# A three-layer embedding tower on one core: one more product tile split for GpSimd, loads issued in another order, gathers of the second batch moved, and reads of PSUM placed elsewhere

### What does this kernel compute?

```python
# B=1024 rows, F=39 fields, D=16; W0: (39*39,128), W1, W2: (39*64,128); all float32
e = stack([tbl_f[ids[:, f]] for f in range(39)], axis=1)            # (1024, 39, 16), gathered
h = e
for i, (W, b) in enumerate(((W0, b0), (W1, b1), (W2, b2))):
    z = einsum('bfd,bgd->bfgd', e, h)                               # outer products of fields
    cur = relu(einsum('bfgd,fgl->bld', z, W.reshape(39, -1, 128)) + b[None, :, None])
    if i != 2: h, direct = cur[:, :64], cur[:, 64:]
    else:      direct = cur
    outs.append(direct)
z = concatenate(outs, axis=1).sum(-1)                               # (1024, 256)
h = concatenate([z, dense_ctx], axis=1)                             # (1024, 272)
h = relu(h @ W_top1 + b_top1)                                       # 512 wide
h = relu(h @ W_top2 + b_top2)                                       # 256 wide
y = h @ W_top3                                                      # (1024, 1)
```

### What was edited?

- `KINDS`: unit 19 goes from F to G, so each round has 12 F, 10 G and 2 D units. In round 0 the G units below 16 are subtracted on VectorE instead.
- VectorE's subtraction follows its unit by 1 unit in rounds -3 and -2 and by 4 after that (before: by 2).
- The turn of a round moves from unit 1 to unit 3 (unit 8 in every fourth, "fresh", round); ScalarE's copy of it from unit 2 to unit 11 (14), the copy of the embeddings from unit 0 to 6, `take2` from unit 0 to 5.
- Layer 1 accumulates in `curM[0]` and layer 2 in `curM[1]` in every round (before: they alternate).
- SyncE issues `xq`, `xr` and `xs` loads interleaved by unit, in place of all `xs` first.
- GpSimd gathers 4 fields of the second batch at once, 22 after the signal `x_begun`, and 13 within round 0 (before: all 39 in a row ahead of round 0).

```diff
-KINDS = "GFGFDGFGFF" + "FGFGDFGFGF" + "FGFF"
+KINDS = "GFGFDGFGFF" + "FGFGDFGFGG" + "FGFF"
-LAG_SUB = 2
+LAST_AT = 5
@@ kind
-    return "D" if k == "G" and r < 0 else k
+    return "D" if k == "G" and (r < 0 or (r == 0 and u < 16)) else k
+def fresh(r):
+    return (r + 3) % PER_B == 0
+def turn_at(r):
+    return 8 if fresh(r) else 3
+def copy_at(r):
+    return 14 if fresh(r) else 11
+def lag(r):
+    return 1 if r < -1 else 4
+EARLY_FIELDS, BETWEEN = 4, 26
...
         def l0_bank(s):
-            return curM[0] if s == 1 else curY
+            return curM[1] if s == 1 else curY
@@ gpsimd
+                if r == 0:
+                    b, gathers = 1, list(range(BETWEEN, F))
-            for f in range(F):
+            for f in range(BETWEEN):
+                if f == EARLY_FIELDS:
+                    pool.wait_ge(x_begun, 1)
                 gather(f, 1, gathered[1])
@@ sync, round_
+                for u in range(A_END, UNITS):
+                    if u == copy_at(r) and t < STEPS:
+                        sp.wait_ge(xc_copied, t + 1 + LOOP * j)
...
+                        write_x(t + LOOP * j, t % 2)
+                    if u == A_END and t - 1 < STEPS:
...
+                        load_xq(t - 1 + LOOP * j, (t - 1) % 2)
+                    if u in (A_END + 3, A_END + 6, A_END + 9) and t - 1 < STEPS:
...
+                        load_xr(t - 1 + LOOP * j, (t - 1) % 2, (u - A_END) // 3 - 1)
+                    if u == copy_at(r) + 3 and t < STEPS:
...
+                            load_xs(t + LOOP * j, p)
@@ sync, opening: after load_xs(2, p)
+            sp.sem_inc(x_begun, 1)
@@ vector, round_
-                    if NUM[r, u] >= LAG_SUB:
-                        lo = ORDER[NUM[r, u] - LAG_SUB]
-                        if kind(*lo) == "D":
+                    for back in (1, 4):
+                        lo = ORDER[NUM[r, u] - back] if NUM[r, u] >= back else None
+                        if lo is not None and lag(lo[0]) == back and kind(*lo) == "D":
                             subtract(*lo, j)
@@ scalar, round_
-                    if u == 0 and r >= 1:
+                    if u == 6 and r >= 1 and fresh(r) and r <= STEPS - 4:
+                        copy_emb((r + 3) // PER_B, j)
+                    if u == LAST_AT and r >= 1:
                         take2(r - 1, j)
-                    if u == 0 and r >= 1 and (r + 3) % PER_B == 0 and r <= STEPS - 4:
-                        copy_emb((r + 3) // PER_B, j)
-                    if u == 2 and 0 <= r <= STEPS - 4:
+                    if u == copy_at(r) and 0 <= r <= STEPS - 4:
                         copy_xc(r + 3, j)
@@ tensor, round_
-                        if u == 0 and r >= 1:
-                            pe.wait_ge(read2, r + LOOP * j)
-                        contract(r, u, j, curM[r % 2], u == 0, u == A_END - 1)
-                        if u == 1 and 0 <= r <= STEPS - 4:
+                        if u == 0 and r >= 0:
+                            pe.wait_ge(read1, 7 * (r + 1) + RU * j)
+                        contract(r, u, j, curM[0], u == 0, u == A_END - 1)
+                        if u == turn_at(r) and 0 <= r <= STEPS - 4:
...
-                        if u == A_END:
-                            pe.wait_ge(read1, 7 * (r + 1) + RU * j)
-                        contract(r, u, j, curM[(r + 1) % 2], u == A_END, u == C_END - 1)
+                        if u == A_END and r == 0:
+                            pe.wait_ge(read0, 7 * 2)
+                        if u == A_END and r >= 1:
+                            pe.wait_ge(read2, r + LOOP * j)
+                        contract(r, u, j, curM[1], u == A_END, u == C_END - 1)
```

More of the change, by code:

```diff
@@ L227, in cin_tower @@
         xT_written = [sem(f"xT_written{i}") for i in range(2)]
+        x_begun = sem("x_begun")
         xs_loaded = [sem(f"xs_loaded{i}") for i in range(4)]
@@ L302, in round_ @@
                     load_ids(2 + 2 * j, 0)
-                if gathers and part == 0:
+                if gathers and r > 0 and part == 0:
                     pool.wait_ge(turned, 4 * (b - 1) + 8 * j)
@@ L310, in round_ @@
                         subtract(r, u, j)
-                    if gathers and n == 2 and part == 0:
+                    if gathers and r > 0 and n == 2 and part == 0:
                         pool.wait_ge(idx_loaded[b % 2], 16 * (b // 2) + 16 * j)
@@ L370, in round_ @@
                 t = r + 3
[L371 to L378, removed]
-                        sp.nop(nofuse=True)
[L380 to L387, removed]
-                        sp.nop(nofuse=True)
-                        load_xr(t + LOOP * j, t % 2, k)
+                for u in range(A_END, UNITS):
+                    if u == copy_at(r) and t < STEPS:
+                        sp.wait_ge(xc_copied, t + 1 + LOOP * j)
+                        sp.nop(nofuse=True)
+                        write_x(t + LOOP * j, t % 2)
+                    if u == A_END and t - 1 < STEPS:
+                        sp.wait_ge(z_ready, NUM[r, A_END] + 1 + ZU * j)
+                        sp.nop(nofuse=True)
+                        load_xq(t - 1 + LOOP * j, (t - 1) % 2)
+                    if u in (A_END + 3, A_END + 6, A_END + 9) and t - 1 < STEPS:
+                        sp.wait_ge(z_ready, NUM[r, u] + 1 + ZU * j)
+                        sp.nop(nofuse=True)
+                        load_xr(t - 1 + LOOP * j, (t - 1) % 2, (u - A_END) // 3 - 1)
+                    if u == copy_at(r) + 3 and t < STEPS:
+                        sp.wait_ge(xT_written[t % 2], 32 * (t // 2 + 1) + 16 * LOOP * j)
+                        sp.nop(nofuse=True)
+                        for p in range(4):
+                            sp.wait_ge(z_ready, NUM[r - 1, C_END + p] + 1 + ZU * j)
+                            sp.nop(nofuse=True)
+                            load_xs(t + LOOP * j, p)
             sp.dma_start(idx[0][:, :], ids[0:P, :]).then_inc(first_idx_loaded[0], 16)
@@ L715, in take1 @@
                         act.wait_ge(sumA, s - 1 + LOOP * j)
-                take(i, h2, curM[r % 2], bias1, read1, direct[s % 2][H:P, :])
+                take(i, h2, curM[0], bias1, read1, direct[s % 2][H:P, :])
             def take2(s, j):
@@ L721, in take2 @@
                     act.wait_ge(sumB, s - 1 + LOOP * j)
-                relu(last[s % 2][:, :], curM[(s + 1) % 2][:, :], bias2[:, :], read2)
+                relu(last[s % 2][:, :], curM[1][:, :], bias2[:, :], read2)
             def round_(r, j=0):
```

### What does the profiler show before the change?

How to read it: one execution, slowest core, us unless ns; L and a number is a source line. 1 busy time by engine, 2 the same in 40 slices (tenths; PEclk the granted TensorE clock), 3 DMA queues, 4 the chain that set the end, 5 groups by cost and what they waited for, 6 DMA issues and landing times.

```text
span 1312.9 us, 16444 instructions
## 1 busy us (share of the span) xinstructions
PE 1238.5 (94%) x3980; PEld 727.0 (55%) x3980; DVE 1043.5 (79%) x937; ACT 719.6 (55%) x903; POOL 1003.7 (76%) x605
## 2 busy tenths in 40 slices
PE   0189999999999999999999999999999999999999
PEld 0145665555556555555556555555565566655545
DVE  2078788988888889888888898888888988879831
ACT  1136555665565665655655656556556666556442
POOL 7786688988888889888888898888888965556621
PEclk9989999999999999999999999999999999999999
DMA  9297456666544456655545566655545556655100
GB/s 182 51 214 159 109 116 129 143 144 136 120 112 113 116 127 141 143 138 116 118 112 117 125 140 144 142 120 114 116 113 119 140 141 141 128 117 130 27 0 1
DMA packets 103455, 157.98 MB, mean 120 GB/s; under 512 B 20954, under 2 KB 33131, under 8 KB 103245
## 3 DMA queue, kind: packets, MB, share of 16 engines
q1 hardware_dynamic: 93179, 154.16, 51.3%
q0 software_dynamic: 10176, 2.70, 2.2%
HBM read 152.91 MB, written 6.19 MB: 121 GB/s over the span
## 4 chain that ended last, share of the span: by engine, by line
PE 56%; POOL 22%; issue 18%; DVE 2%; DMA 1%; ACT 1%; POOLq 0%; SPq 0%; DVEq 0%; ACTq 0%
PE curM L815 26%; POOL zl L291 13%; POOL emb L280 9%; PE curM L832 7%; PE curM L824 6%; PE curM L825 6%; PE curY L815 5%; PE h L910 1%; DVE z L528 1%; PE curY L832 1%; PE curY L825 1%; PE curY L824 1%; DMA xs<-xT 0%; PE curY L910 0%; PE xk L910 0%
## 5 line engine op out<-in xcount | busy, mean ns | idle before, releaser
L291 POOL TENSOR_TENSOR zl<-z,zh 128x1024 fp32r<-128x1024 f32 (+1 forms) x281 | 673.2, 2401 | 223.8 <-ACT zh L660 214.1
L528 DVE TENSOR_TENSOR z<-xr,h 128x1024 f32<-128x1024 f32 x576 | 668.4, 1211 | 18.9 <-PE curM L815 13.9
L815 PE MATMUL curM<-z,wf 128*128 128x512 f32 (+2 forms) x1290 | 583.6, 601 | 0.0
L660 ACT ACTIVATE zh<-z 128x1024 fp32r<-128x1024 f32 (+1 forms) x352 | 367.9, 1054 | 287.0 <-DVE z L528 247.2
L280 POOL DMA_INDIRECT emb<-in_tbl_dram,idx x312 | 326.3, 1046 | 67.9 <-issue 57.3
L824 PE MATMUL curM<-zh,wl 128*128 128x512 f32 (+1 forms) x642 | 345.6, 538 | 5.1 <-ACT zh L660 4.2
L815 PEld LDWEIGHTS curM<-z,wf 128*128 128x128 f32 (+2 forms) x1290 | 227.7, 189 | 211.7 <-issue 190.1
L581 DVE TENSOR_TENSOR zl<-z,zh 128x1024 fp32r<-128x1024 f32 (+1 forms) x71 | 136.3, 1920 | 163.6 <-ACT zh L660 162.7
L825 PE MATMUL curM<-zh,wh 128*128 128x512 f32 (+1 forms) x642 | 252.4, 393 | 0.0
L832 PE MATMUL curM<-zl,wh 128*128 128x512 f32 (+1 forms) x642 | 204.5, 400 | 4.8 <-POOL zl L291 2.5
L824 PEld LDWEIGHTS curM<-zh,wl 128*128 128x128 f32 (+1 forms) x642 | 121.8, 190 | 78.6 <-issue 49.6
(11 more groups left out here) (97 smaller groups left out, 354.8 us busy)
## 6 DMA issues: line engine op xcount, KB each, us to landing
xr<-xT SPq DMA_DIRECT2D x384, 192.0 KB, 6.1
xs<-xT SPq DMA_DIRECT2D x288, 156.0 KB
xq<-xT SPq DMA_DIRECT2D x64, 256.0 KB, 5.7
emb<-in_tbl_dram,idx POOLq DMA_INDIRECT x312
xs<-xT SPq DMA_DIRECT2D x64, 78.0 KB
xT<-xc SPq DMA_DIRECT2D x32, 78.0 KB
xr<-in_L_rec_W_dram SPq DMA_DIRECT2D x16, 144.0 KB, 6.9
xT<-xc SPq DMA_DIRECT2D x32, 40.0 KB
```

The lines of the kernel that those rows point to most:

```text
L291: nc.gpsimd.tensor_tensor(zl[0:n, SNUM[r, u] % NL, :], z[0:n, z_slot(r, u), :], zh[0:n, SNUM[r, u] % NH, :], ALU.subtract).then_inc(lo_poo ...
L528: return nc.vector.tensor_tensor(z[:, slot, :].rearrange("p (a n) -> p a n", a=2), x, h, ALU.mult)
L660: nc.scalar.activation(zh[0:n, SNUM[r, u] % NH, :], z[0:n, z_slot(r, u), :], ACT.Copy).then_inc(hi_ready, 1)
L815: mm = nc.tensor.matmul(cur[:, :], wf[rows, full_at(u), a, :], z[rows, z_slot(r, u), a * N:(a + 1) * N], start=start and i == 0, stop=stop ...
```

### How fast was the old version?

| what | value |
|---|---|
| median of three runs | 1315.13 us |
| the profiled execution: its time, its span | 1314.69 us, 1312.9 us |
| PE busy over the span | 1238.5 us (94%) |
| VectorE, ScalarE, GpSimd busy | 1043.5 (79%), 719.6 (55%), 1003.7 us (76%) |
| PE busy from 355 to 510 us | 154.29 of 155 us |
| GpSimd busy from 355 to 510 us | 132.35 of 155 us |
| start of the turn in round 0, in round 16 | 115.67 us, 713.67 us |
| granted clock from 60 to 80, 80 to 100, then from 100 us | 0.74, 0.83, 1.00 |
| first layer-0 product on VectorE | 63.33 us |
| PE starts layer 1 of round 0 | 110.85 us |

### Did it help?

Change in run time: +0.52%.

The changed kernel takes 1321.24 us (median of ten runs, 1319.04 to 1324.59) against 1314.33 us of the kernel before (ten runs): a ratio of 1.0052 with the interval [1.0038, 1.0066]. It is slower by about 7 us, where 1305.5 us was forecast. The profiled execution took 1327.91 us, 6.7 us over the median, so the single losses read from it are on the large side.

The account below looks back on a forecast made before the run. The prediction took TensorE to set the pace: 1315.1 - 9.6 (unit 19) + 1 (late GpSimd) - 1 (shorter lag) + 1 (extra subtractions) = 1306.5 us, leaned down to 1305.5, range 1300 to 1311 us.

Parts of the forecast that it names:

- The moved turns, copies, loads and banks can't shorten the steady rounds: Steady rounds, 355 to 510 us: TensorE busy 154.29 of 155 us, so only less work on TensorE shortens them.
- Unit 19 saves 0.30 us in each of 32 rounds: Steady rounds: a full unit (1.70 us) becomes a split one (1.40 us) on TensorE, saving 9.6 us if GpSimd keeps up.
- a late GpSimd: Allowance of 1 us added to the time for rounds in which GpSimd, 96% busy by the sum, still lags.
- ScalarE's wait before its copy goes away: ScalarE's 171.3 us of waiting, 5.7 us a round, nearly vanishes, so GpSimd can hold one more subtraction.
- The opening: Start of the kernel: first gathers to first `xs` load untouched; about 1 us gained and at most 1 us lost.
- the shorter lag: Opening: the first subtraction follows its unit sooner, giving back about 1 us of the 1.8 us TensorE waits.
- the extra subtractions: Round 0: six more subtractions on VectorE eat its lead but cost at most 1 us.
- The last 1 us taken off: Opening: less gathering beside the first loads, so the forecast leans from 1306.5 down to 1305.5 us.
- The strongest way to the other side: Gathering and fresh rounds: GpSimd lags and late loads stall VectorE, 0.5 us a round more, 1327 us; slower 0.06.
- GpSimd falling behind: In the 24 gathering rounds GpSimd, at 96% by the sum, can't keep up; part of the 1327 us case.
- late loads stalling VectorE in fresh rounds: Fresh rounds: `xs` loads issued at unit 14 to 17, needed at 20, hold VectorE; part of the 1327 us case.

### Why was the prediction wrong?

The main cause of the slowdown is one that the prediction never priced: VectorE's hardware loop jumps back while the DMA engines are still full of loads. The prediction's sum has no term for the moved loads. The change moves the loads of `xs` from the start of a round to its end, among those of `xr`, where the loop of eight rounds jumps. In the trace before, VectorE stood 0.73 us at the jump; after, it stood 7.42 and 8.15 us at the two jumps. With VectorE's loop written out and nothing else changed, the kernel took 1310.6 us in place of 1321.2. With the loop kept but jumping in front of unit 8, where no load is under way, the gaps were 0.87 and 0.53 us and the time 1312.1 us. By these two runs 9 to 11 us hang on it, and without it the change would have been faster than the kernel before (ratio 0.9971 and 0.9966).

That the jump waits for its instructions is inferred. The Trainium skill, "Runtime: NRT & Kernel Launch", section "Instruction fetch mechanics", says that a taken branch to code outside the instruction memory's window forces a DMA fetch before the engine can go on. The trace agrees with it as far as it goes: no packet of the instruction queues landed from 443.5 to 446 us, while loads held 98.3% of the DMA engines, six landed from 446 to 450.9 us, and VectorE went on at 450.93 us; whose packets they were it does not say. In the run with VectorE written out, ScalarE stood 4.70 us at its own jump at the same place.

Point by point:

- **"The moved turns, copies, loads and banks can't shorten the steady rounds, because TensorE is busy in 154.29 of 155 us."** This failed twice: the moves can shorten the rounds, and they can also cost, as at the jump. With unit 19 put back to full precision and all else as changed, four rounds without a jump took 147.4 to 147.6 us against 148.3 to 149.6 before, 0.5 us a round less up to round 24 and 0.2 us behind it. The matmul rows of before overlap, so short waits don't show as idle time. Over rounds 4 to 8 its weight loads waited eight times for GpSimd's `zl`, 3.2 us in all, and with unit 19 put back twice for a `zl`, 0.5 us (rows below). Busy at 99.5% was not proof that TensorE alone set the round. Over 24 rounds the gain is about 11 us, an estimate from these two figures. No run has the new order without the new opening, so that these waits are the whole of it is read from the rows and not shown.
- **"Unit 19 saves 0.30 us in each of 32 rounds, 9.6 us, less 1 us for a late GpSimd."** The size of the saving was right where nothing disturbs it: a plain round fell from 36.86 to 36.51 us. The allowance was mis-sized. Putting unit 19 back made the changed kernel about 5 us faster (1316.9 us), so the unit cost 5 us net and did not bring 9.6. GpSimd was 93% busy (138.2 of 149.2 us, rounds 12 to 16), and GpSimd was not alone. Over rounds 4 to 28 TensorE's weight loads waited 13.3 us for GpSimd's `zl` and 10.6 us for VectorE's; with unit 19 back these were 4.6 and 2.7 us. The prediction weighed GpSimd's time alone, but a subtraction of VectorE that begins while one of GpSimd runs ends about 1.1 us after it, and those of VectorE averaged 2.02 us in place of 1.75. How much of the 5 us hangs on each of the two engines is not shown.
- **"ScalarE's wait before its copy goes away, and so GpSimd will hold."** The wait did go, from 171.3 to 5.4 us, and it was needed: unit 19 alone on the kernel before took 1350.4 us, with rounds of 39 us.
- **"The opening: 1 us gained by the shorter lag, 1 us lost by the extra subtractions."** It cost more. With the opening put back (gathers, kinds and lag together) the kernel took 1318.4 us against about 1321.2, by the ratios to the kernel before about 3.7 us less. By the rows the mis-sized term is that for the extra subtractions: from 85 to 130 us TensorE's weight loads waited 8.4 us for VectorE's `zl`, and 1.8 us with the opening put back. The lag of 4 already holds in round -1, where VectorE makes all the subtractions and has no lead: TensorE then waits 1.63 us for the first one and takes back most of the 2 us that the shorter lag had won. The last 1 us taken off, for less gathering beside the first loads, did not come: VectorE's first layer-0 product starts at 63.51 us, before at 63.33 us.
- **The strongest way to the other side**, GpSimd falling behind and late loads stalling VectorE in fresh rounds, was named with a chance of 0.06 for slower. GpSimd's part is in the 5 us of unit 19. The late loads alone did not slow TensorE where no jump was near: with unit 19 put back VectorE waited 16.6 us for `xs` in rounds 12 to 16, and TensorE was busy throughout. Neither part is the main cause, and the jump was in neither.

The rows of the first point, the weight loads' waits for `zl` in rounds 4 to 8, first in the kernel before and then in the changed one with unit 19 put back:

```profile
PEld curM L832 <- POOL zl L291: 3.2, 8, 0.6
```

```profile
PEld curM L859 <- DVE zl L608: 0.3, 1, 0.3
...
PEld curM L859 <- POOL zl L312: 0.2, 1, 0.2
```

As a sum from 1314.3 us: about -11 for the new order, +10.6 for the jump, +5 for unit 19 and +3.7 for the opening give 1322.6; 1321.2 was measured. The terms come from runs that undo one part each, and the first from trace groups, so they may overlap: part of what unit 19 costs is the slow catching up after the jumps.

Loads under way do not by themselves make the jump dear: in the kernel before they filled 93.0% of the DMA engines in the 0.9 us in which VectorE jumped. The traces differ in the stretch just ahead of the jump. First the kernel before, from 436 to 440.4 us, then the changed one, from 438 to 443.5 us:

```profile
q1 hardware_dynamic: 486, 0.85, 78.4%
...
q14 instruction: 1, 0.01, 0.5%
```

```profile
q1 hardware_dynamic: 595, 1.02, 105.9%
```

Before, the loads had slackened and a packet of instructions had landed ahead of the jump; after, none had. The 12 jumps at the end of a round in six kernels all fall one way or the other. Ahead of the four that cost 0.67 to 0.81 us, loads took 44 to 78% over 4 to 5 us and one packet of instructions landed. Ahead of the eight that cost 3.58 us or more, loads took 103 to 106% over 4 to 6 us and none landed. The waits for `xs` that VectorE has ahead of the jump in the changed kernel are not needed for a dear one: with the turn, copies and loads back in their old places but unit 19 on GpSimd, VectorE made its last four products without a wait and then stood 3.58 us, with loads at 104.2% and no packet of instructions in the 4.1 us ahead. So the traces point not to the place of the loads in the program, but to whether they are still landing at full rate as VectorE comes near the jump. That an instruction packet in time is what makes the jump cheap fits all these traces, and no run shows it by itself.

### What carries over to other kernels?

When transfers are moved within a loop's body, look at what else needs the DMA engines there: where engines jump back, the end of the body is a bad place for the largest burst, and each engine's jump can be set elsewhere or written out. Before giving an engine more work, compare its busy share with the time it needs to catch up after the worst round and not with the mean round (93% left too little here), and ask which other engine its work holds up. A busy share near 100% by modelled matmul ends does not show that TensorE alone sets the pace; look at the waits of its weight loads too.

### What did the runs show of the hardware?

- The jump of a hardware loop cost VectorE 0.53 to 0.87 us in the kernel before, in that kernel with unit 19 changed alone, and in the changed kernel with the jump moved. It cost 6.75 to 8.15 us in three kernels in which a burst of 78, 156 and 192 KB loads was landing, and 3.58 us in one with 192 KB loads landing.
- A subtraction of VectorE (`zl<-z,zh`, 128x1024) that begins while GpSimd runs the same kind ends 1.08 to 1.12 us after GpSimd's. This held for all 83 such cases in rounds 4 to 28 of three kernels (before, changed, and changed with unit 19 back), and they took up to 3.44 us. Most of those that began with none running took 1.21 to 1.23 us. VectorE's products, of which one operand lies in PSUM, kept their mean of 1.21 us in all three kernels.
- The loss does not end with the stall. After TensorE had stood for 2.18 and 1.27 us its granted clock was 0.59 and 0.56 on average in two windows of 4 us, and four matmuls took 3.62 us (L842 at 456.85 us) in place of 1.88.
- The time of the changed kernel spread over 5.55 us in ten runs of one program (1319.04 to 1324.59), about as much as that of the kernel before (1313.17 to 1318.64).
